# First attention of a two-layer transformer: softmax denominators by halves, reciprocals and normalisation on VectorE, projections in another order

### What does this kernel compute?

```python
q, k, v = (einsum('bnd,fd->bnf', x, W) split into 16 heads of 64 for W in (Wq, Wk, Wv))   # x: layer-normalised
sim = einsum('bhid,bhjd->bhij', q, k) * 64 ** -0.5
sim = 50.0 * tanh(sim / 50.0)
attn = softmax(where(causal, sim, finfo.min), axis=-1)
out = einsum('bhij,bhjd->bhid', attn, v)
x = x_in + einsum('bnf,df->bnd', out joined to 1024 features, Wo)
```

### What does the change do?

The sums come by halves: two matmuls with 64 columns of ones put a head's denominator on all the 64 rows of PSUM that its values have, half 0 behind the values of chunks 0 and 1, half 1 behind those of chunks 4 and 5. VectorE takes one reciprocal for each half, 128 x 512 from PSUM, and multiplies the values with it straight out of PSUM. The split, the broadcasts and ScalarE's copies are gone. The order of the projections becomes k1, k0, q0, q1, v0, v1, later in the step, and VectorE's order is made anew.

```diff
--- before.py
+++ after.py
@@ -115,9 +115,7 @@
         part = k.sb("a0_part", [P, 2, SEQ])
 
         xn = [part[:, i, :].rearrange("p (t d) -> p t d", d=D) for i in range(2)]
-        rsum = k.sb("a0_rsum", [P, HALF])
-        rhl = k.sb("a0_rhl", [P, 2, HALF], F32R)
-        spread = k.sb("a0_spread", [P, 2, P], F32R)
+        inverse = k.sb("a0_inverse", [P, 2, HALF])
         ot = k.sb("a0_ot", [P, SEQ])
         score_ps = k.ps("a0_score", [P, 2, 2, HALF])
         out_ps = k.ps("a0_out", [P, 2, HALF])
@@ -148,14 +146,12 @@
         scored, tanh_done, exp_done, masked = (sem(f"a0_{n}") for n in ("scored", "tanh", "exp", "masked"))
         pv_done = [sem(f"a0_pv{i}") for i in range(2)]
         added = sem("a0_added")
-        summed, recip, r_high, r_split = (sem(f"a0_{n}") for n in ("summed", "recip", "r_high", "r_split"))
-        spread_made = sem("a0_spread_made")
-        out_evac = [sem(f"a0_out_evac{i}") for i in range(2)]
-        bcast = [sem(f"a0_bcast{i}") for i in range(2)]
+        summed = [sem(f"a0_summed{i}") for i in range(2)]
+        recip = [sem(f"a0_recip{i}") for i in range(2)]
         normed = [sem(f"a0_normed{i}") for i in range(2)]
         wo_done = [sem(f"a0_wo{i}") for i in range(2)]
         x_added = [sem(f"a0_x_added{i}") for i in range(2)]
-        QK_JOBS, V_JOBS = {0: "k0", 2: "q0", 3: "k1", 5: "q1"}, {4: 0, 7: 1}
+        QK_JOBS, V_JOBS = {2: "k1", 4: "k0", 6: "q0", 8: "q1"}, {9: 0, 11: 1}
         ADDS = NCH - 1
         xflat = x[:].rearrange("p t d -> p (t d)")
 
@@ -254,15 +250,7 @@
             nc.scalar.copy(v[p][:, half * (TILES // 2):(half + 1) * (TILES // 2), :].rearrange("p t d -> p (t d)"),
                            misc[:, half, :]).then_inc(evac[f"v{half}"], 1)
 
-        def act_out(act, m, half):
-            if not exists(m):
-                return
-            act.wait_ge(pv_done[half], m + 1)
-            ge(act, wo_done[half], m)
-            nc.scalar.copy(ot[:, half * HALF:(half + 1) * HALF], out_ps[:, half, :]).then_inc(out_evac[half], 1)
-
         def act_step(act, u, p):
-            act_out(act, u - 2, 1)
             if isinstance(u, int) and u == 1:
                 for b in range(1, BATCH):
                     act.wait_ge(xt_stored[b], 48)
...
@@ -320,7 +306,7 @@
             elif g:
                 pe.wait_ge(exp_done, m * len(GROUPS) + g[0] + 1)
             if j == 0:
-                ge(pe, out_evac[half], m)
+                ge(pe, normed[half], m)
                 ge(pe, evac["v1"], m + 1)
                 if isinstance(m, int) and m == 0:
                     pe.wait_ge(xt_done, BATCH)
@@ -335,15 +321,21 @@
 
         def pe_qk(pe, n, p, name):
             which, half = "qk".index(name[0]), int(name[1])
-            if name == "k0":
+            if name == "k1":
                 pe.wait_ge(x_loaded, ((n >> SEQ_BITS) << (SEQ_BITS + 5)) + 32)
                 if isinstance(n, int) and n == 0:
                     pe.wait_ge(xh_done, 1)
                     pe.wait_ge(xl_done, 1)
                 pe.wait_ge(w_split, n + 1)
-                ge(pe, x_added[0], n - 2)
-            ge(pe, {"q0": evac["k0"], "q1": evac["k1"], "k1": x_added[1]}.get(name, evac["k0"]),
-               {"q0": n + 1, "q1": n + 1, "k1": n - 2}.get(name, 0))
+                ge(pe, x_added[1], n - 2)
+            elif name == "k0":
+                ge(pe, recip[0], n - 1)
+            elif name == "q0":
+                pe.wait_ge(evac["k0"], n + 1)
+            else:
+                ge(pe, recip[1], n - 1)
+                if isinstance(n, int) and n < 2:
+                    pe.wait_ge(evac["k1"], n + 1)
             cols = bass.ds(((n >> SEQ_BITS) & 1) * SEQ + half * HALF, HALF)
             terms = [(wh, xh), (wh, xl), (wl, xh)]
             for t, (ws, xs) in enumerate(terms):
@@ -355,7 +347,7 @@
             if exists(n + 1):
                 pe.wait_ge(evac[f"q{half}"], n + 2)
             else:
-                ge(pe, x_added[half], n - 1)
+                ge(pe, recip[half], n)
             if half == 0:
                 if isinstance(n, int) and n == 0:
                     pe.wait_ge(xt_done, 1)
@@ -368,38 +360,30 @@
                                       wv[p][:], start=True, stop=True)
             mm.then_inc(proj[f"v{half}"], 1)
 
-        def pe_sum(pe, m):
-
-            if exists(m + 1):
-                pe.wait_ge(evac["v0"], m + 2)
+        def pe_sum(pe, m, half):
+
+            if half == 0:
+                ge(pe, x_added[0], m)
+                if isinstance(m, int) and m == 0:
+                    pe.wait_ge(evac["v0"], 1)
+                pe.wait_ge(added, m * ADDS + 4)
             else:
-                ge(pe, x_added[0], m)
-            pe.wait_ge(added, m * ADDS + ADDS)
-            for half in range(2):
-                for h in range(2):
-                    row = 32 * (2 * half + h)
-                    mm = nc.tensor.matmul(misc[row:row + 32, 0, :], ones[:, 0:32],
-                                          part[:, h, half * HALF:(half + 1) * HALF], start=True, stop=True)
-            mm.then_inc(summed, 1)
-
-        def pe_bcast(pe, m, half):
-
-            pe.wait_ge(r_split, m + 1)
-            if half == 1:
-                if exists(m + 1):
-                    pe.wait_ge(evac["v1"], m + 2)
+                if exists(m + 2):
+                    pe.wait_ge(evac["k1"], m + 3)
                 else:
                     ge(pe, x_added[1], m)
-            if isinstance(m, int) and m == 0 and half == 0:
-                pe.wait_ge(spread_made, 5)
-            for t in range(2):
-                mm = nc.tensor.matmul(misc[:, half, :], spread[:, half, :], rhl[:, t, :], start=t == 0, stop=t == 1)
-            mm.then_inc(bcast[half], 1)
+                pe.wait_ge(added, m * ADDS + ADDS)
+            for h in range(2):
+                mm = nc.tensor.matmul(misc[h * DH:(h + 1) * DH, half, :], ones[:],
+                                      part[:, h, half * HALF:(half + 1) * HALF], start=True, stop=True)
+            mm.then_inc(summed[half], 1)
 
         def pe_wo(pe, m, p, half):
             if half == 0:
                 pe.wait_ge(wo_loaded[p], 16 * (m >> 1) + 16)
             pe.wait_ge(normed[half], m + 1)
+            if exists(m + 1):
+                pe.wait_ge(evac[f"v{half}"], m + 2)
             for t in range(TILES // 2):
                 tile = half * (TILES // 2) + t
                 mm = nc.tensor.matmul(misc[:, half, t * P:(t + 1) * P], ot[:, tile * P:(tile + 1) * P],
@@ -415,6 +399,10 @@
                 if exists(prev):
                     for c in both:
                         pe_pv(pe, prev, 1 - p, c)
+                    if i in (0, 4):
+                        pe_sum(pe, prev, i // 4)
+                if i == 10 and exists(prev):
+                    pe_wo(pe, prev, 1 - p, 0)
                 for c in both:
                     if c in QK_JOBS and exists(nxt):
                         pe_qk(pe, nxt, 1 - p, QK_JOBS[c])
@@ -422,13 +410,6 @@
                         pe_v(pe, u, p, V_JOBS[c])
                 if i == 0 and exists(before):
                     pe_wo(pe, before, p, 1)
-                if exists(prev):
-                    if i >= 8:
-                        pe_bcast(pe, prev, (i - 8) // 2)
-                    if i == 4:
-                        pe_sum(pe, prev)
-                    if i == 10:
-                        pe_wo(pe, prev, 1 - p, 0)
 
 
         def dve_split(dve, n, p, name):
@@ -445,10 +426,11 @@
                 dve.wait_ge(exp_done, m * len(GROUPS) + g + 1)
             steps = []
             if g == 0:
-                ge(dve, summed, m)
+                ge(dve, summed[0], m)
                 steps.append(("copy", slice(0, P), chunk_of(prob[p], 0, (0, P)), None))
                 steps.append(("add", slice(P, HALF), chunk_of(prob[p], 0, (P, HALF)), chunk_of(prob[p], 1)))
             elif g == 1:
+                ge(dve, summed[1], m)
                 steps.append(("add", slice(HALF, SEQ), chunk_of(prob[p], 4), chunk_of(prob[p], 5)))
             for i in range(*GROUPS[g]):
                 half, j, width, _ = CHUNKS[i]
@@ -465,25 +447,17 @@
                     ins = nc.vector.tensor_tensor(part[:, :, cols], a, b, ALU.add)
                 ins.then_inc(added, 1)
 
-        def dve_recip(dve, m):
-            dve.wait_ge(summed, m + 1)
-            ge(dve, bcast[1], m)
-            nc.vector.reciprocal(rsum[:], misc[:, 0, :]).then_inc(recip, 1)
-
-        def dve_r_high(dve, m):
-            dve.wait_ge(recip, m + 1)
-            nc.vector.tensor_copy(rhl[:, 0, :], rsum[:]).then_inc(r_high, 1)
-
-        def dve_r_low(dve, m):
-            dve.wait_ge(r_high, m + 1)
-            nc.vector.tensor_tensor(rhl[:, 1, :], rsum[:], rhl[:, 0, :].bitcast(F32), ALU.subtract)\
-                .then_inc(r_split, 1)
+        def dve_recip(dve, m, half):
+            dve.wait_ge(summed[half], m + 1)
+            ge(dve, normed[half], m)
```

(21 more changed lines are left out.)

### What does the profiler show before the change?

How to read it: one execution, slowest core, us unless ns; L and a number is a source line. 1 busy time by engine, 2 the same in 40 slices (tenths; PEclk the granted TensorE clock), 3 DMA queues, 4 the chain that set the end, 5 groups by cost and what they waited for, 6 DMA issues and landing times. The chain is left out here.

```text
span 2105.8 us, 40771 instructions
## 1 busy us (share of the span) xinstructions
PE 1771.6 (84%) x12116; PEld 1049.4 (50%) x12164; DVE 1393.2 (66%) x2902; ACT 1199.7 (57%) x1712; POOL 516.2 (25%) x826
## 2 busy tenths in 40 slices
PE   3999999999999999942946499999999986667992
PEld 2555555555555555532943133333333325437992
DVE  5577777777777777752558688888778733434665
ACT  3888888888888888710622246565556672203441
POOL 0111111111111111124443111221212223352441
PEclk8999999999999999965977679999999996778996
DMA  4111111111111111031232513223232203011224
GB/s 166 46 36 36 35 35 35 35 35 35 35 35 34 35 34 33 14 111 47 63 88 96 166 29 57 45 41 56 32 52 47 38 1 125 23 48 45 60 61 135
DMA packets 101133, 114.79 MB, mean 55 GB/s; under 512 B 15467, under 2 KB 75212, under 8 KB 100397
## 3 DMA queue, kind: packets, MB, share of 16 engines
q1 hardware_dynamic: 90294, 98.12, 17.3%
q0 software_dynamic: 6592, 13.56, 2.0%
q10 hardware_dynamic: 4160, 2.10, 0.3%
HBM read 78.86 MB, written 34.41 MB: 54 GB/s over the span
## 5 line engine op out<-in xcount | busy, mean ns | idle before, releaser
L1115 ACT ACTIVATE a_p<-a_score 128x1024 f32<-128x1024 f32 (+3 forms) x384 | 300.8, 810 | 222.0 <-PE a_score L1132 218.4
L1220 DVE TENSOR_REDUCE a_mx<-a_misc 128x1 f32<-128x512 f32 (+3 forms) x768 | 377.0, 550 | 62.8 <-PE a_misc L1163 37.3
L279 ACT ACTIVATE a_p<-a_score 128x1024 f32<-128x1024 f32 (+3 forms) x384 | 293.4, 811 | 29.7 <-PE a_score L311 27.3
L1160 PE MATMUL a_misc<-a_k,a_q 72*128 72x512 bf16 (+3 forms) x768 | 254.5, 352 | 54.3 <-DVE a_out L1297 22.1
L232 POOL TENSOR_SCALAR_AFFINE_SELECT a_p<-a_p 128x256 f32<-128x256 f32 x256 | 124.0, 514 | 713.5 <-ACT a_p L292 713.5
L330 PE MATMUL a_out<-a_p,a_v 128*64 128x512 f32 (+3 forms) x1536 | 290.0, 499 | 0.0
L311 PE MATMUL a_score<-a_q,a_k 64*128 64x512 f32 (+3 forms) x2304 | 270.8, 362 | 12.2 <-ACT a_p L279 5.2
L292 ACT ACTIVATE a_p<-a_p 128x2560 f32<-128x2560 f32 (+1 forms) x128 | 273.1, 2134 | 1.0
L311 PEld LDWEIGHTS a_score<-a_q,a_k 64*128 64x128 f32 x2304 | 185.8, 186 | 103.6 <-issue 38.1
L465 DVE TENSOR_TENSOR a_part<-a_part,a_p 128x1024 f32<-128x1024 f32 (+3 forms) x256 | 224.0, 875 | 8.0 <-ACT a_p L292 1.4
L1095 POOL TENSOR_SCALAR_AFFINE_SELECT a_p<-a_p 128x256 f32<-128x256 f32 x256 | 113.6, 447 | 435.8 <-ACT a_p L1115 434.9
(11 more groups left out here) (209 smaller groups left out, 2710.0 us busy)
## 6 DMA issues: line engine op xcount, KB each, us to landing
a_xt<-xt SPq DMA_DIRECT2D x31, 512.0 KB, 3.3
a_q<-qk_parts SPq DMA_DIRECT2D x144, 64.0 KB
a_k<-qk_parts SPq DMA_DIRECT2D x144, 64.0 KB
e_xs<-f_x_rows SPq DMA_DIRECT2D x110, 64.5 KB
add_got<-f_y_entries SPq DMA_DIRECT2D x12, 512.0 KB, 5.4
qk_parts<-p_part SPq DMA_DIRECT2D x24, 256.0 KB, 2.3
xt<-a_p SPq DMA_DIRECT2D x9, 512.0 KB, 3.6
a_w<-in_l_attn_w SPq DMA_DIRECT2D x32, 128.0 KB, 2.2
```

Source lines behind the costliest of these rows:

```text
L279: nc.scalar.activation(chunk_of(prob[p], c), score_ps[:, c % 2, :, 0:width], ACT.Tanh, scale=scale / clamp).then_inc(tanh_done, 1)
L1115: nc.scalar.activation(prob[s % RING][:, :, 0:width], score_ps[:, s % 2, :, 0:width], ACT.Exp, scale=scale).then_inc(exp_done, 1)
L1160: mm = nc.tensor.matmul(misc[:, bank, 0:keys], q_st[bn][0:ROWS, h, t * P:(t + 1) * P], k_st[bn][0:ROWS, h, key0:key0 + keys], start=True, ...
L1220: nc.vector.tensor_reduce(m[c][:, h, t:t + 1], misc[:, bank, 0:keys], AX_X, ALU.max).then_inc(free, 1)
```

### What were the times without the change?

| what | value |
|---|---|
| time, median of 3 runs (lowest, highest) | 2116.92 us (2108.5, 2121.35) |
| profiled execution: time, span | 2107.57 us, 2105.8 us |
| first attention, 120 to 430 us: TensorE busy | 306.93 of 310.00 us |
| the same stretch: VectorE, ScalarE, GpSimd busy | 218.23, 250.63, 60.20 us |
| the same stretch: granted TensorE clock, share of full speed | 1.00 |
| one unit, from its first scores at 385.84 us to the next unit's at 412.34 us | 26.50 us |

### Did it help?

Change in run time: +0.67%.

The changed kernel takes 2129.89 us by the median of 17 runs, the kernel before 2115.1 us by 17 runs beside it: a ratio of 1.0067 (95% interval 1.0048 to 1.0087), about 15 us slower. The profiled execution took 2136.32 us, with a span of 2134.6 us.

The account below looks back on a forecast made before the run. The prediction took TensorE as the limit through the first attention: near -19 us of saved work over 32 units and about +43 us of waits before k1 in 29 units gave +24 us, 2141 us, range 2110 to 2168.

Parts of the forecast that it names:

- The wait before k1: First attention: TensorE stands still before k1 until VectorE's addition to x ends, about 1.5 us in 29 units, about 43 us.
- the place of the reciprocal alone: VectorE's order: second reciprocal fits as a total, but the addition to x behind the first (3.35 us) delays k1.
- the other waits: Sums on added, q1 on the second reciprocal, scores on tanh behind a later exponential: met with a microsecond or less spare.
- The saving on TensorE: Sums and broadcasts of about 2.5 us go, two sums of about 1.9 come: -0.6 us a unit, near -19 us.
- The other side: TensorE reaches k1 late, through scores waiting for tanh or sums starting early; only the saving remains, 2098 us.

### Why was the prediction right in its direction and too high in its size?

**The cause.** The change makes the kernel slower because, from the first half's sum to the second's, VectorE has more to do in a row than TensorE. VectorE runs the new first reciprocal (3.36 us), the addition to x (0.63), the additions of the last group (3.39) and the split of k1 (the projection of k for half 1; 0.68) back to back, 7.8 us. TensorE has about 6.5 us of work there, up to the weights of the second sum. It stands still where it first needs something of that row, ahead of k1: 1.6 us in each of 29 units, 45.4 us in all. With a scaling of 0.69 us in place of the first reciprocal, which leaves out the division, and the second reciprocal left, the wait is gone and the kernel takes 2066.97 us, 0.983 of before. With the second replaced and the first left it takes 2123.4 us, 1.009 of before, and the wait stays.

**The wait before k1: right.** The prediction had TensorE stand 1.5 us before projection k1 in 29 units, about 43 us, because k1 overwrites the PSUM half that the addition to x reads and that addition stands behind the reciprocal. The trace of the changed kernel shows 29 such waits, of 1.6 us, 45.4 us together.

**That the place of the reciprocal alone makes it: half right.** The prediction laid the wait to the addition standing behind the reciprocal. With the two exchanged and nothing else moved, the wait before k1 went, but the kernel took 2170.54 us, 1.030 of before: VectorE then idles for the output projection, the reciprocal starts 1.84 us behind the sum, and the second sum waits 2.3 us for the split of k1 at the end of the row. In about two units of five TensorE's granted clock fell as well, and these took 1.5 us longer than the others. What costs is thus that the first reciprocal stands between the two sums, and not only that it stands ahead of the addition. No run moved it behind the split, so that such an order would be faster is not shown.

**That the other waits are met with little to spare: right, and it matters.** In the changed kernel the split of k1 ends 0.28 us ahead of the weight load of the second sum. That is all the room there was behind the 1.59 us before k1. Had only that wait gone and the row stayed, the second sum would have waited for about 1.3 us, an estimate from these two. The exchange ended the row 1.37 us later still, so it could only move the wait.

**The saving on TensorE: the term that was mis-sized.** The prediction took 2.5 us of sums and broadcasts away, put 1.9 back, and booked 0.6 us a unit, 19 us. With the reciprocals replaced by scalings, so that nothing waits, a unit is 25.63 us where it was 26.50: 0.87 us, or 28 us over 32 units. The work itself was sized rightly: TensorE's busy time was 26.24 us a unit before (306.93 of 310 us) and is 25.63 there (310.00 of 310), 0.6 less. The rest is idle time, 3.07 of 310 us before, 0.26 us a unit. The prediction put it at nothing, holding that the removed steps of ScalarE and VectorE ended no wait worth naming. In the kernel before, from 120 to 430 us, it stood ahead of the narrow scores and of the sums (the last number of each line), and which part of the change removed it no run tells apart:

```profile
L311 PE MATMUL a_score<-a_q,a_k 64*128 64x256 f32 x138 | 14.4, 313 | 1.5
...
L381 PE MATMUL a_misc<-a_part,ones 128*32 128x512 f32 x96 | 12.8, 604 | 0.7
L311 PE MATMUL a_score<-a_q,a_k 64*128 64x128 f32 x138 | 11.5, 271 | 0.8
```

**The sum: near, and in part by luck.** Predicted +43 - 19 = +24 us, 2141 us; the medians differ by 14.8 us (2129.89 against 2115.1). The ratio of 1.0067 lies within 1% of before, to which the prediction gave a chance of 0.32; the likelier case, slower by over 1% with 0.55, did not come. Taken whole, both terms were booked too low, and the two errors cancel in part. With the first reciprocal replaced by a scaling the kernel takes 36.5 us less than the kernel before (2066.97 against 2103.44; 95% interval 28 to 45 us), where 19 were booked. With the second replaced, which is the same work less for VectorE and keeps the wait, it takes 56.4 us more than that (2123.4), where 43 were booked. In the traces of these two the first attention ends at 874.3 and 927.3 us. The 29 waits listed, 45.4 us, do not cover the 53.0 us between them; of the rest, 5.6 us lie behind the last full unit, where the pipeline runs empty. In two pairs of traces of the changed kernel and the kernel before, the end of the first attention moved by 26.1 and 18.6 us. The unchanged stages behind it took between 1190 and 1203 us in those four traces, so what parts the medians from the traces stays open.

**The other side.** The way to a faster kernel that the prediction named, k1 reached late enough to wait for nothing, did not occur; but its time of 2098 us was too high, as the kernels without the wait took 2067 us on chips where the kernel before took 2103 to 2110.

### What carries over to other kernels?

When work moves to an engine that has room in total, add up what it does in a row between two points where the limiting engine needs it, and compare that with the limiting engine's own work between them: here 7.8 us against 6.5, though VectorE was busy for only 75% of the stretch. The first wait that the trace shows may be only where that row is met first; look at how much room the next wait has before moving something. Putting a short stand-in for one of two equal instructions, and then for the other, tells place from total in one pair of runs.

### What was not expected of the hardware?

A reciprocal of 128 x 512 from PSUM takes 3.35 us, a scaling of the same tile in the same place 0.69 us; the reciprocal takes 4.9 times as long. The Trainium skill's page "VectorE: DVE Perf Modes", in "First, the fixed hardware budget", says that the reciprocal runs as an iterative divide with a repeat count of 8. The trace agrees as far as the reciprocal is much the slower of the two, by 4.9 times; that the repeat count is the reason no run here shows.

With the addition ahead of the reciprocal TensorE's granted clock fell behind some of the longer waits. Windows of that kernel (length, then PE, PEld, DVE, ACT and POOL busy in us, the granted clock, DMA share and GB/s):

```profile
420.00:422.00 2.00, 0.00 (x0) 0.00 (x0) 1.93 (x4) 1.18 (x2) 2.00 (x4) 1.00 0.00 0
422.00:424.00 2.00, 1.78 (x7) 0.71 (x7) 0.69 (x2) 0.00 (x0) 1.20 (x3) 0.92 0.00 0
424.00:426.00 2.00, 2.00 (x10) 1.28 (x10) 0.83 (x2) 1.45 (x2) 0.00 (x0) 0.50 0.00 0
```

TensorE is idle from 420 to 422 us, and from 424 to 426 us it has 0.50 of full speed, the lower of its two levels, 1.2 GHz. Its wide scores take 2.87 us there and 1.67 us one pair of chunks earlier:

```profile
416.42 1.67 PE L297 MATMUL a_score<-a_q,a_k 64*128 64x512 f32 x12
...
424.44 2.87 PE L297 MATMUL a_score<-a_q,a_k 64*128 64x512 f32 x12
```

Five units of that kernel from 120 to 430 us take 29.6 us and the others about 28.1, and the clock falls in these five alone. So a wait of TensorE can cost more than its own length, here 1.5 us more. With the change as made, where the wait is 1.6 us and not 2.3, the clock fell in two units of one trace from 120 to 430 us (mean 0.99), and in the other trace the mean is 1.00, as in the kernel before.
